# A later ring slot for the context keys, and a last weight unit loaded in two halves

**Trace summary.** How to read it: one execution, slowest core, us unless ns; L and a number is a source line. 1 busy time by engine, 2 the same in 40 slices (tenths; PEclk the granted TensorE clock), 3 DMA queues, 4 the chain that set the end, 5 groups by cost and what they waited for, 6 DMA issues and landing times.

```text
span 305.6 us, 4441 instructions; the slowest of 8 cores (301.7 to 305.6 us)
## 1 busy us (share of the span) xinstructions
PE 275.8 (90%) x1762; PEld 121.7 (40%) x1762; DVE 168.2 (55%) x398; ACT 132.4 (43%) x254; POOL 0.6 (0%) x6
## 2 busy tenths in 40 slices
PE   8799999999999978989788788999999999996764
PEld 3543444753333336554334545533333333331222
DVE  0875447388999969789746743554532332331221
ACT  1411234389757868999978542341011011010110
POOL 0000000000000000000000000000000000000000
PEclk9999999997999999999999999999999999999999
DMA  7999999987399999999999999999999999999991
GB/s 209 327 328 343 351 339 337 339 308 278 116 278 323 343 335 343 344 345 313 372 330 351 317 323 327 354 335 347 352 334 351 338 344 335 329 323 358 334 350 33
DMA packets 14139, 97.27 MB, mean 318 GB/s; under 512 B 1595, under 2 KB 1979, under 8 KB 2598
## 3 DMA queue, kind: packets, MB, share of 16 engines
q1 hardware_dynamic: 14118, 96.98, 94.0%
HBM read 96.85 MB, written 0.13 MB: 317 GB/s over the span
## 4 chain that ended last, share of the span: by engine, by line
PE 57%; DMA 19%; ACT 12%; DVE 8%; issue 3%; SPq 0%; DVEq 0%
DMA ring<-in_weights 17%; PE ps L1576 14%; PE ps L1601 6%; PE ps L337 5%; PE ps L317 5%; PE ps L701 5%; PE ps L213 4%; PE ps L1931 2%; PE ps L245 2%; DMA ring<-in_la_ctx 2%; ACT work L1339 2%; ACT ring L1904 2%; ACT ring L1893 1%; ACT L182 1%; PE ps L725 1%
## 5 line engine op out<-in xcount | busy, mean ns | idle before, releaser
L1576 PE MATMUL ps<-ring,work 128*64 128x512 f32 x216 | 49.2, 595 | 2.4 <-DMA ring<-in_weights 1.9
L1655 ACT COPY work<-ps 128x512 f32<-128x512 f32 x8 | 4.7, 587 | 75.4 <-PE ps L1585 75.4
L1931 PE MATMUL ps<-ring 128*128 128x512 f32 x64 | 31.5, 631 | 0.0
L701 PE MATMUL ps<-ring,work 128*64 128x512 f32 x128 | 28.2, 595 | 0.0
L1576 PEld LDWEIGHTS ps<-ring,work 128*64 128x64 f32 x216 | 14.7, 136 | 29.6 <-issue 24.2
L1601 PE MATMUL ps<-ring,work 128*64 128x512 f32 x88 | 20.2, 595 | 2.7 <-DMA ring<-in_weights 2.7
L213 PE MATMUL ps<-ring,work 128*64 128x256 f32 (+1 forms) x128 | 13.8, 357 | 5.0 <-DMA ring<-in_weights 1.5
L1712 DVE TENSOR_SCALAR work<-ps 128x512 f32<-128x512 f32 x8 | 5.5, 690 | 22.9 <-PE ps L1576 22.9
L1931 PEld LDWEIGHTS ps<-ring 128*128 128x128 f32 x64 | 11.7, 195 | 13.7 <-issue 13.6
L701 PEld LDWEIGHTS ps<-ring,work 128*64 128x64 f32 x128 | 8.9, 138 | 18.5 <-issue 18.5
L1710 DVE TENSOR_SCALAR work<-ps 128x512 f32<-128x512 f32 x7 | 4.8, 692 | 20.6 <-PE ps L1576 20.5
(11 more groups left out here) (375 smaller groups left out, 420.2 us busy)
## 6 DMA issues: line engine op xcount, KB each, us to landing
ring<-in_weights SPq DMA_DIRECT2D x81, 1024.0 KB, 23.1
work<-in_weights SPq DMA_DIRECT2D x9, 1024.0 KB, 21.5
ring<-in_la_ctx SPq DMA_DIRECT2D x2, 512.0 KB, 6.7
work<-in_rope SPq DMA_DIRECT2D x1, 512.0 KB, 10.4
vectors<-in_vectors SPq DMA_DIRECT2D x1, 219.5 KB, 7.5
work<-in_table SPq DMA_DIRECT2D x1, 192.0 KB
work<-in_expert_b SPq DMA_DIRECT2D x1, 192.0 KB
x_rows<-in_x SPq DMA_DIRECT2D x1, 128.0 KB, 7.8
```

The lines of the kernel that those rows point to most:

```text
L701: last = pe.matmul(ps[64 * half:64 * half + 64, BC[j % 2], :], value[:, KC * kh + c, :], ring.unit(name)[:, c, :], start=kh == 0 and c == ...
L1576: last = pe.matmul(out[64 * half:64 * half + 64, :], (xt if centred else xn)[:, c, :], ring.unit(name)[:, 2 * (c % 2) + half, :], start=ce ...
L1931: last = pe.matmul(out, lhs, rhs, start=c == 0, stop=c == KC - 1)
```

**Old kernel.**

- time, median of 3 runs: 308.25 us (307.86 to 309.96)
- profiled execution, its own time: 307.43 us
- its span, slowest core (all cores): 305.6 us (301.7 to 305.6)
- TensorE busy: 275.8 us, 90%
- VectorE busy: 168.2 us, 55%
- ScalarE busy: 132.4 us, 43%
- HBM read: 96.85 MB, 317 GB/s over the span
- share of the 16 DMA engines in the queue of the weights: 94.0%
- chain that ended last: TensorE 57%, DMA 19%, ScalarE 12%, VectorE 8%

**Task.**

```python
x = x + _L0_xattn_ref(ctx_1024, _layernorm(x), ...)      # latent attention over the context
x = x + _L0_attn_ref(_layernorm(x), ...)                 # oscillator: 32 heads, damped two-state scan
x = x + _L0_ffn_ref(_layernorm(x), ...)                  # ternary weights, 8-bit activations
x = x + _L1_xattn_ref(_layernorm(x), ctx_1024, ...)      # context attention: its keys and values are made early
x = x + _L1_attn_ref(_layernorm(x), ...)                 # linear attention
x = x + _L1_ffn_ref(_layernorm(x), ...)                  # 8 experts, top 2, swiglu

# the oscillator, from the state weights on
bc = jnp.einsum('bti,oi->bto', value, W_bc).reshape(Bsz, Tlen, H, 4, N)
bc = bc / (jnp.sqrt(jnp.sum(bc * bc, axis=-1, keepdims=True)) + EPS)
# scan over t with z, s; then y = (y + skip * value) * silu(gate), and y @ W_out.T
```

**Modification.**

`ctx_k` moves in `LOADS` from behind `ca_k` to behind `ffn2_1`. Until then every load from `os_bc7` to `ffn2_1` takes the slot that the load behind it took before: `os_bc7` a slot that is free from the start, `os_bc14` that of `os_v1` instead of `os_bc0`, `os_g1` that of `os_bc6` instead of `os_bc7`. From `ffn2_2` on, the slots' former holders are those of before. `ctx_k` itself gets the slot of `os_bc9`. ScalarE's first copy of a key piece comes behind its second sum of magnitudes (of `ffn1_1`), and `turn(2)` on TensorE still waits for it.

`ex7_d1` is loaded by two transfers, by halves of its columns, as `la_ctx` was already; the two share a semaphore, renamed to `first_half`. TensorE waits for the first half, does 8 of the 16 matmuls, and waits for the second.

```diff
-LOADS = ([..., "ca_ctx", "ca_k", "ctx_k"] + [f"os_bc{n}" for n in range(16)] + [f"ffn1_{n}" for n in range(4)]
-         + ["os_g0", "os_g1", "ffn2_0", "ffn2_1", "ffn2_2", "os_o0", "os_o1", "ffn2_3", "ca_v", "ctx_v"]
+LOADS = ([..., "ca_ctx", "ca_k"] + [f"os_bc{n}" for n in range(16)] + [f"ffn1_{n}" for n in range(4)]
+         + ["os_g0", "os_g1", "ffn2_0", "ffn2_1", "ctx_k", "ffn2_2", "os_o0", "os_o1", "ffn2_3", "ca_v", "ctx_v"]
...
+HALVED = ("la_ctx", "ex7_d1")
...
-        if name == "la_ctx":
-            sp.dma_start(slot[:, 0:UNIT // 2], source[:, 0:UNIT // 2]).then_inc(self.m.ctx_half, 16)
+        if name in HALVED:
+            sp.dma_start(slot[:, 0:UNIT // 2], source[:, 0:UNIT // 2]).then_inc(self.m.first_half, 16)
             slot, source = slot[:, UNIT // 2:], source[:, UNIT // 2:]
         sp.dma_start(slot, source).then_inc(self.loaded[self.slot[name]], 16)
...
         norm.scalar_columns(act, 1)
-        m.context_copy(act, 0)
         act.wait_ge(projected, 1)
...
         m.magnitudes(act, 0, 1)
+        m.context_copy(act, 0)
         act.wait_ge(run_ready, 5)
...
                 name = f"ex{e}_d{part}"
-                ring.wait(pe, name)
+                if name in HALVED:
+                    pe.wait_ge(m.first_half, 32)
+                else:
+                    ring.wait(pe, name)
                 for n in range(2 * part, 2 * part + 2):
+                    if name in HALVED and n == NF - 1:
+                        ring.wait(pe, name)
```

More of the change, by code:

```diff
@@ L34 @@
 WORK_SLOTS = 3
-LOADS = (["la_ctx", "la_k", "la_q", "la_v", "la_o", "os_v0", "os_v1", "ca_ctx", "ca_k", "ctx_k"] + [f"os_bc{n}" for n in range(16)] + [f"ffn1_{n}" for n in range(4)]
-         + ["os_g0", "os_g1", "ffn2_0", "ffn2_1", "ffn2_2", "os_o0", "os_o1", "ffn2_3", "ca_v", "ctx_v"]
+LOADS = (["la_ctx", "la_k", "la_q", "la_v", "la_o", "os_v0", "os_v1", "ca_ctx", "ca_k"] + [f"os_bc{n}" for n in range(16)] + [f"ffn1_{n}" for n in range(4)]
+         + ["os_g0", "os_g1", "ffn2_0", "ffn2_1", "ctx_k", "ffn2_2", "os_o0", "os_o1", "ffn2_3", "ca_v", "ctx_v"]
          + ["ca_q", "ca_o", "li_q", "li_k", "li_v", "li_o"]
@@ L294, in tensor @@
         pe.wait_ge(m.consts, 16)
-        pe.wait_ge(m.ctx_half, 16)
+        pe.wait_ge(m.first_half, 16)
         ring.wait(pe, "la_ctx")
@@ L463, in vector @@
             if t == 0:
-                dve.wait_ge(m.ctx_half, 16)
+                dve.wait_ge(m.first_half, 16)
             if t == KC // 2:
@@ L1773, in __init__ @@
         self.ps = whole.enter_context(nc.psum_tensor("ps", [P, 8, 512], F32))
-        (self.consts, self.x_loaded, self.x_ready, self.ctx_half, self.quantized, self.params_loaded, self.ffn_done, self.stored,
+        (self.consts, self.x_loaded, self.x_ready, self.first_half, self.quantized, self.params_loaded, self.ffn_done, self.stored,
          self.rope_loaded, self.ctx_turned, self.ffn_hidden, self.constants_loaded) = (
-            self.sem(n) for n in ("consts", "x_loaded", "x_ready", "ctx_half", "quantized", "params_loaded", "ffn_done", "stored",
+            self.sem(n) for n in ("consts", "x_loaded", "x_ready", "first_half", "quantized", "params_loaded", "ffn_done", "stored",
                                    "rope_loaded", "ctx_turned", "ffn_hidden", "constants_loaded"))
```

**Estimate beforehand.** The prediction took the stream of weights to bound the kernel: 308.25 us, less 3.1 for one unit loaded ahead of the gap and 0.4 for the halved last unit, gives 304.8 us, range 303.3 to 306.6.

**After the run.** Run time went down by 1.2%.

The changed kernel takes 305.57 us in the median of 7 runs (305.2 to 307.07). The kernel before, run beside it, takes 309.93 us in the median of 7. The ratio is 0.9884 with a 95% interval of 0.9856 to 0.9913, so 3.6 us less (0.0116 x 309.93). It is taken from the fast executions alone (one of the kernel before took 320.47 us), so it is not the quotient of the two medians. On three of the four chips of the experiments most cores were granted about 0.9 of TensorE's clock or less; what the times from there can't say is told with them.

The account below looks back on a forecast made before the run.

Parts of the forecast that it names:

- The stream runs dry from 76 to 82 us: Weight loads, 76 to 82 us: DMA shares 0.07, 0.00 and 0.25, as next loads await slots of the first state weights.
- One unit less behind the gap, 3.1 us: Weight stream behind the gap: one more unit loaded ahead leaves 1.05 MB less to bring at 341 GB/s, 3.1 us.
- The queue stays fed, so the lead lasts to the end: Loads from `ffn2_2` on: the waits are the old ones, the queue at least 15 us deep, so the lead should last.
- The compute chain comes forward too: TensorE at the gate: its 1.75 us wait for the second gate unit was cited; no separate term in the sum.
- The copy on ScalarE has time: ScalarE's later copy of a key piece: it has time until TensorE turns the third state part; no time added.
- The halved last unit, 0.4 us: End of the kernel: work on a first half begins at 297.58 us, matmuls end at 301.5 instead of 301.9; at most 1.0.

**Why the prediction was right.**

The forecast was 304.8 us with a range of 303.3 to 306.6 and 0.64 on a gain of over 1%. The changed kernel took 305.57 us, 0.9884 of the time before with an interval of 0.9856 to 0.9913: 3.6 us less where 3.5 us were forecast. From 308.25 us, where the forecast started, the ratio gives 304.7 us.

The main cause is the stream of weights, which sets the end and twice ran short of a free slot, from 66 to 72 us and from 76 to 82 us. Taking the slot of the context keys later lets one more 1 MB unit be loaded ahead of these gaps, and the stream stays a unit ahead. The number that shows it: with the change whole but one ring slot less, the kernel took 0.9991 of the time before (0.9969 to 1.0013) instead of 0.9884, and the DMA engines moved 266 GB/s from 60 to 90 us, against 275 before the change and 307 with it.

Point by point:

- *The stream runs dry from 76 to 82 us.* Read from the slowest core, and true of it alone: its DMA share there was 0.11, on the other seven cores 0.52 to 0.92. The gap that all eight shared came earlier, from 66 to 72 us, while the loads waited for the value weights to be used. That one is what the change filled (a mean share of 0.98 instead of 0.60); the later one only in part (0.74 instead of 0.57). Of the 0.95 MB won, some 0.67 MB come from the first (324 against 213 GB/s over 6 us). The forecast needed only that a unit more is loaded ahead, and that holds for either gap. So this step was wrong about seven cores; that it cost the forecast nothing is luck.
- *One unit less behind the gap, 3.1 us.* Right in size. In the mean the cores had 0.95 MB more loaded between 60 and 90 us, and at the end, from 290 to 305 us, 0.65 MB less to load. Worked out at 341 GB/s these are 2.8 and 1.9 us. The second figure is of one execution of each kernel, and the timed ratio is the better measure. On one chip the worth of the slot can be read with the last unit halved on both sides: cores at a clock of 0.98 or more spanned 300.6 us with the whole change and the gate's matmuls done twice (23 cores), and 303.4 us with one ring slot less (84 cores), so 2.8 us. With the slot move alone, ten cores at such a clock spanned 3.7 us (four of them) and 2.6 us (six) less than such cores of the kernel before. And with the slot move alone the cores moved 304 GB/s from 60 to 90 us, with the halved unit alone 266.
- *The queue stays fed, so the lead lasts to the end.* Right. From 105 to 270 us no load on the slowest core landed sooner than 16.4 us after its issue, and the DMA share is 1.00 from 90 to 290 us. The Trainium skill, HBM Reference, section Specifications (TRN2), says that the two cores of a pair share a domain and have some 358 GB/s each; this case's trace agrees roughly, with 335 to 341 GB/s on a core while all eight stream. From 90 to 290 us every core of both kernels kept 335 to 339 GB/s, so what the stream had lost by then was not made good.
- *The compute chain comes forward too.* It did: the step behind the gate began at 109.36 us instead of 112.63 on the slowest cores. But it is not what shortens the kernel. With the gate's matmuls done twice that step began at 113.64 us (in the mean of eight cores at 112.6 us, against 111.1 before the change), and the two runs with every core at a full or nearly full clock took 304.96 and 305.50 us, against 307.02 us and more before.
- *The copy on ScalarE has time.* Right: it ended at 101.12 us, ahead of the turn at 103.93 us that waits for it. With it moved and one slot less the kernel was no slower than before (0.9991).
- *The halved last unit, 0.4 us.* This term is not shown, and not refuted. Alone it moved the mean span of cores at a clock of 0.98 or more by +0.3 us (16 cores) and by -0.6 us (24 cores); with the whole change but one slot less, by -0.5 us (84 cores against 94). In the kernel before TensorE waited 0.38 to 0.77 us for the last unit on seven of eight cores; in the changed kernel it waits on one of eight, for 0.18 us, and with one slot less on one of eight, for 0.81 us. But from the start of the turn ahead of the last two units to the last matmul it took 5.8 us in the mean before, 5.6 us with one slot less and 5.2 us with the whole change, and with one slot less TensorE waited for the unit ahead on five cores, before the change on three. So part of the wait only moved to that unit. The reasoning that its worth is bounded by the unit before it held: on the slowest core TensorE runs the last two units in one piece of 3.67 us behind ScalarE's copy, with no wait for either. How much of that is owed to the halves stays open, since the slot move alone was never timed with all cores at their full clock.

**What to carry to other kernels.**

Where a stream of loads sets the end, look on every core, and not only on the slowest, for the stretches in which its queue is empty and ask what holds the slots then. A slot reserved for a result long before that result is written is worth one unit of loading where the queue runs dry, here some 3 us of 308, and taking it later costs only the order of one copy. A wait that disappears beside it, like the one at the gate, is no evidence for its own share: put the work back and see whether the time follows.

**What the runs showed of the hardware.**

The same kernels ran at two quite different limits. On one of the four chips of the experiments most runs had all cores at a mean granted clock of 0.98 or more, and the kernel before took about 308 us. On the other three most cores stood at 0.9 or less over the whole run (0.81 in long stretches, as from 290 to 300 us with the slot move alone), and it took 314 us and more. With the slot move alone TensorE was still at work there when the stream had ended. A gain in the stream is out of sight in such times. The Trainium skill, TensorE: Matmul & The Clock Gate, section Seeing it yourself, tells of a current limit that takes the whole die to 13/16, which is 0.8125. The stretches at 0.81 agree with that level, and the runs at 0.98 or more, of the same kernels, show that it doesn't always come. But it didn't take whole dies here: it went by pairs of cores. In one profiled execution with only the last unit halved, cores 2 and 3 had a mean clock of 0.855 and 0.856, and cores 0 and 1 of the same die 0.994 and 0.989.

The cores also do not begin alike. In the first 8 us of the kernel before, cores 1, 3, 5 and 7 moved 217, 221, 217 and 222 GB/s and cores 0, 2, 4 and 6 only 146, 151, 148 and 142. From 8 to 60 us all lay between 335 and 339. In every profiled execution it was one core of each pair (0 and 1, 2 and 3, and so on) that moved less, but not always the same one: with the gate's matmuls done twice it was cores 1, 3, 5 and 7. These 0.6 MB (73 GB/s x 8 us) are close to 2 us of stream, and no run here tells their cause.
